# Reordering one pipelined delta-rule stage: which engine does what, and when

**Trace summary.** One profiled execution on the slowest core, in us unless ns is written; L12 is line 12 of the kernel. 1 busy time (PEld: TensorE's weight loads), 2 busy tenths in 40 slices (PEclk: granted clock), 3 DMA queues, 4 the chain that ended last, 5 costly groups with the idle time before them and its releaser, 6 DMA issues. The chain is left out here.

```text
span 4768.5 us, 104428 instructions
## 1 busy us (share of the span) xinstructions
PE 4072.2 (85%) x45031; PEld 2470.0 (52%) x45090; DVE 2336.5 (49%) x4106; ACT 1674.7 (35%) x2632; POOL 1302.4 (27%) x1755
## 2 busy tenths in 40 slices
PE   7789759999974875878899869999999999999869
PEld 3333555555542743435745536666555665555646
DVE  5943244445553234343132246666666666666541
ACT  2047222121120111323111145555655555555432
POOL 2000110000015042230000035555555555555412
PEclk9689759999986985888899878999999998999879
DMA  1000000000021420000100000000000000000000
GB/s 46 1 1 1 28 25 1 10 10 0 11 82 41 153 89 26 0 0 23 54 0 0 6 10 8 9 8 8 10 11 8 10 8 8 8 8 8 6 14 18
DMA packets 37963, 91.85 MB, mean 19 GB/s; under 512 B 6992, under 2 KB 27251, under 8 KB 33998
## 3 DMA queue, kind: packets, MB, share of 16 engines
q1 hardware_dynamic: 27150, 69.45, 4.3%
q0 software_dynamic: 6144, 11.62, 0.8%
q10 hardware_dynamic: 4224, 4.19, 0.3%
HBM read 69.96 MB, written 20.45 MB: 19 GB/s over the span
## 5 line engine op out<-in xcount | busy, mean ns | idle before, releaser
L2503 PE MATMUL ps<-h_normT,h_w 128*128 128x512 f32 (+1 forms) x1008 | 441.0, 544 | 69.2 <-DVE h_xx L3091 62.5
L3025 DVE SCALAR_TENSOR_TENSOR h_cv<-h_raw,h_cw,h_cv 128x1023 f32<-128x1023 f32 (+2 forms) x288 | 384.2, 1335 | 20.0 <-ACT h_cv L2852 18.9
L3169 DVE SCALAR_TENSOR_TENSOR h_st<-h_st,d_gcs,ps 128x64 f32<-128x64 f32 x448 | 122.5, 274 | 386.6 <-PE ps L2800 386.6
L2400 POOL TENSOR_TENSOR h_gm<-h_gm,h_tmp 128x15 f32<-128x15 f32 (+7 forms) x480 | 265.2, 552 | 37.6
L2851 ACT ACTIVATE h_raw<-ps 128x512 f32<-128x512 f32 x192 | 114.1, 594 | 447.5 <-PE ps L2503 446.8
L2503 PEld LDWEIGHTS ps<-h_normT,h_w 128*128 128x128 f32 x1008 | 171.2, 197 | 174.6 <-issue 157.1
L837 PE MATMUL ps<-a_probT,a_v 128*128 128x512 f32 x512 | 227.6, 603 | 0.8 <-DVE a_probT L975 0.8
L1965 PE MATMUL ps<-h_normT,e_wgu 128*128 128x512 f32 (+1 forms) x448 | 204.4, 600 | 4.5 <-DMA e_wd<-in_e_wd 3.4
L2399 POOL TENSOR_TENSOR h_tmp<-h_gm 128x15 f32<-128x15 f32 (+7 forms) x480 | 188.9, 394 | 65.0 <-DVE h_gm L3078 29.9
L1124 POOL MEMSET r_zero<- 128x2048 f32 x1 | 1.8, 1804 | 728.0 <-POOLq L54 728.0
L2800 PEld LDWEIGHTS ps<-h_st,h_mT 64*64 64x64 f32 x1792 | 91.2, 134 | 196.7 <-issue 192.3
(11 more groups left out here) (538 smaller groups left out, 9489.2 us busy)
## 6 DMA issues: line engine op xcount, KB each, us to landing
m_wgu<-in_m_wgu SPq DMA_DIRECT2D x8, 1408.0 KB
h_w<-in_d_w SPq DMA_DIRECT2D x48, 128.0 KB
m_wd<-in_m_wd SPq DMA_DIRECT2D x8, 704.0 KB
m_rows_in<-r_zero SPq DMA_DIRECT2D x4, 1024.0 KB
e_xe<-m_rows_in SPq DMA_DIRECT2D x8, 512.0 KB
m_rows_out<-e_y ACTq DMA_DIRECT2D x8, 512.0 KB
e_wgu<-in_e_wgu SPq DMA_DIRECT2D x1, 3520.0 KB
a_t_raw<-in_t_w SPq DMA_DIRECT2D x4, 768.0 KB
```

Source lines behind the costliest of these rows:

```text
L2400: c.link(pool.tensor_tensor(target, target, part, ALU.subtract))
L2503: last = pe.matmul(ps[:, PROJ[m], lo:hi], w[:, kind, k, :], hT[:, k, b * S + tb * BANK + lo:b * S + tb * BANK + hi], start=(k == 0), stop= ...
L3025: dve.scalar_tensor_tensor(out=d, in0=raw[:, kind, 0:S - back], scalar=tap(pr, kind, TAPS3 - 1 - back), in1=d, op0=ALU.mult, op1=ALU.add). ...
```

**Starting point.**

| | us |
|---|---|
| time, median of 3 | 4737.97 |
| profiled execution, its own time | 4770.52 |
| its span in the profile | 4768.5 |
| TensorE busy in the span | 4072.2 (85%) |
| VectorE busy | 2336.5 (49%) |
| ScalarE busy | 1674.7 (35%) |
| GpSimd busy | 1302.4 (27%) |
| TensorE busy from 2800 to 4560 us, where the units run | 1607.67 of 1760.00 |

**Reference program.**

```python
def step(Sstate, xs):
    q_t, k_t, v_t, g_t, b_t = xs
    Sstate = Sstate * jnp.exp(g_t)[..., None, None]
    kv = jnp.einsum('bhk,bhkv->bhv', k_t, Sstate)
    delta = (v_t - kv) * b_t[..., None]
    Sstate = Sstate + k_t[..., :, None] * delta[..., None, :]
    o_t = jnp.einsum('bhk,bhkv->bhv', q_t, Sstate)
    return (Sstate, o_t)
...
var = jnp.mean(o * o, -1, keepdims=True)
o = o * lax.rsqrt(var + EPS) * norm_weight * jax.nn.sigmoid(z)
return o.reshape(Bsz, Sl, VDIM) @ w_out.T
```

**Modification.** GpSimd multiplies the output by its gate (`gated`) ahead of the other work of a step; ScalarE copies both output halves first and squares them later. The third of the four quarters that feed the substitution is copied by VectorE, and ScalarE copies the other two before its second part of evictions. VectorE transposes and gathers before the pT additions instead of after them. The convolutions are moved: one out of the key side, the next unit's to the states from q = 9 on. TensorE does the second half of the key products and the decay sums ahead of the second value product. The two halves of the last output product move behind the small inverse products, each by itself, and a piece of the projection takes the first one's place.

```diff
 # GpSimd
@@ sided
                 pool.wait_ge(sub, SUBS * (f[0] + 1))
+                if f[0]:
+                    pool.wait_ge(wk, 2 * f[0])
@@ step
+                if t:
+                    gated(t)
                 if f:
                     scaled(f)
                 if t:
                     squares(t)
                 if f:
                     last_quarter(f, t)
-                if t:
-                    gated(t)
-                if f:
                     solve(f)
 # TensorE
@@ key_side
                     key_products(f, 0)
+                if f:
+                    hold(k_ev, 3 * f[0] + 3)
+                    key_products(f, 1)
+                    pe.wait_ge(at_d, 2 * f[0] + 1)
+                    decay_upto(f)
                 if t:
                     hold(sqo_d, 2 * n)
                 values_and_keys(1)
-                if f:
-                    hold(k_ev, 3 * f[0] + 3)
-                    key_products(f, 1)
                 key_sums(0)
                 key_sums(1)
-                if f:
-                    pe.wait_ge(at_d, 2 * f[0] + 1)
-                    decay_upto(f)
@@ states, beside(c)
-                        inverse_z(f, (lambda k: project(p, 5, k)) if p else None)
-                    if c == 12:
-                        if t:
-                            pe.wait_ge(xa, 4 * n + 3)
-                        if f:
-                            inverse_zt(f, (lambda k: out_part(t, 3, 0) if k == 0 else None) if t else None)
-                        elif t:
-                            out_part(t, 3, 0)
+                        inverse_z(f, (lambda k: project(p, 5, k) if k < 3 else None) if p else None)
+                    if c == 12 and f:
+                        inverse_zt(f, (lambda k: project(p, 5, 3) if k == 0 else None) if p else None)
                     if c == 13:
                         if f:
                             inverse_below(f)
                         if t:
+                            pe.wait_ge(xa, 4 * n + 3)
+                            out_part(t, 3, 0)
+                    if c == 14:
+                        if f:
+                            inverse_above(f)
+                        if t:
                             out_part(t, 3, 1)
-                    if c == 14 and f:
-                        inverse_above(f)
 # ScalarE
@@ compacted
-                for r in range(3):
+                for r in range(2):
                     act.activation(y[quarter(r), :, :], nT[quarter(r), :, side(r)], ACT.Copy).then_inc(nc_d, 1)
@@ step
                 if t:
-                    outputs(t, 0)
+                    outputs(t)
                 if f:
-                    key_squares(f)
+                    key_squares(f, (0,))
                 if t:
-                    outputs(t, 1)
+                    output_squares(t, 0)
                 if f:
+                    key_squares(f, (1,))
                     decays(f)
+                if t:
+                    output_squares(t, 1)
                 parts(0)
+                if f:
+                    compacted(f)
                 parts(1)
...
                 for g in range(2):
-                    if f and g == 1:
-                        compacted(f)
                     act.wait_ge(wk, 2 * n + g + 1)
@@ outputs(t, a), split into outputs(t) and output_squares(t, a)
+                if t[0]:
+                    act.wait_ge(y_p, 4 * t[0])
+                for a in range(2):
+                    act.wait_ge(o_p, NC3 * t[0] + NC3)
+                    act.activation(chunks(o[:], a), outs(a), ACT.Copy).then_inc(o_d, 1)
 # VectorE
+            def third_quarter(f):
+                dve.wait_ge(nt_d, 2 * f[0] + 2)
+                dve.tensor_copy(y[quarter(2), :, :], nT[quarter(2), :, side(2)]).then_inc(nc2_d, 1)
@@ diagonals
-                dve.wait_ge(nc_d, 3 * (n + 1))
+                dve.wait_ge(nc_d, 2 * (n + 1))
+                dve.wait_ge(nc2_d, n + 1)
@@ step
                     decayed_pairs(f, 0)
-                    convolve(f, 6)
                     decayed(f, 1)
                     decayed_pairs(f, 1)
+                    third_quarter(f)
+                    diagonals(f)
+                    gather(f)
                 for g in range(2):
...
-                if f:
-                    diagonals(f)
-                    gather(f)
                 for q in range(NC3 - 1):
...
-                    if f and q in (1, 2):
-                        convolve(f, q + 6)
+                    if f and q in (1, 2, 3):
+                        convolve(f, q + 5)
...
-                    if f and q == 8:
+                    if f and q == 7:
                         for k in range(2):
                             scatter(f, k)
...
-                    if f and q == 14:
+                    if f and q == 13:
                         below(f)
-                    if p and q in (3, 5, 6, 9, 10, 12):
-                        convolve(p, (3, 5, 6, 9, 10, 12).index(q))
+                    if p and q in (9, 10, 11, 12, 14):
+                        convolve(p, (9, 10, 11, 12, 14).index(q) + (q > 11))
+                    if p and q == 11:
+                        convolve(p, 3)
```

More of the change, by code:

```diff
@@ L2267, in heads3 @@
                  "sqvr", "bepd", "kev", "vev", "seg", "decd", "dbd", "egp", "egx", "qed", "qsqd", "kk", "ntd", "atd",
-                 "ncd", "nc3d", "xtd", "nqd", "ndd", "sub", "xmd", "xdd", "nx", "yd", "y4d", "xy", "xd", "tt", "xtx", "uwp", "wd", "ud", "wk", "mtd", "ptd",
+                 "ncd", "nc2d", "nc3d", "xtd", "nqd", "ndd", "sub", "xmd", "xdd", "nx", "yd", "y4d", "xy", "xd", "tt", "xtx", "uwp", "wd", "ud", "wk", "mtd", "ptd",
                  "sp", "sd", "loc", "op", "od", "sqod", "sqa", "msp", "lnd", "rsd", "rz", "ond", "yp", "xa")
@@ L2271, in heads3 @@
          sqv_r, bep_d, k_ev, v_ev, seg, dec_d, db_d, eg_p, egx, qe_d, qsq_d, kk, nt_d, at_d,
-         nc_d, nc3_d, xt_d, nq_d, nd_d, sub, xm_d, xd_d, nx, y_d, y4_d, xy, x_d, tt, xtx, uw_p, w_d, u_d, wk, mt_d, pt_d,
+         nc_d, nc2_d, nc3_d, xt_d, nq_d, nd_d, sub, xm_d, xd_d, nx, y_d, y4_d, xy, x_d, tt, xtx, uw_p, w_d, u_d, wk, mt_d, pt_d,
          s_p, s_d, loc, o_p, o_d, sqo_d, sqa, ms_p, lnd, rs_d, rz, on_d, y_p, xa) = (ph.sem(n) for n in names)
@@ L2857, in gate_logits, with key_squares @@
                 act.activation(zs[:, b, half(tb)], ps[:, GATE[tb], :], ACT.Sigmoid).then_inc(zv, 1)
-            def key_squares(f):
+            def key_squares(f, some=range(2)):
                 n = f[0]
-                for a in range(2):
+                for a in some:
                     act.wait_ge(k_ev, 3 * n + 1) if a else act.wait_ge(trk, n + 1)
@@ L2993, in step, with outputs, output_squares @@
                     inverse_pieces(f)
[L2995 to L3002, removed]
+            outs = lambda a: ps[:, C3 + a, :].rearrange("p (j n) -> p j n", n=CH3)
+            chunks = lambda v, a: v.rearrange("p (j a n) -> p a j n", a=2, n=CH3)[:, a]
+            def outputs(t):
+                if t[0]:
[3 more added lines that the diff above has]
+                    act.activation(chunks(o[:], a), outs(a), ACT.Copy).then_inc(o_d, 1)
+            def output_squares(t, a):
+                act.wait_ge(o_p, NC3 * t[0] + NC3)
+                act.activation(chunks(sqo, a), outs(a), ACT.Square).then_inc(sqo_d, 1)
             def end(t):
-                outputs(t, 0)
-                outputs(t, 1)
+                outputs(t)
+                for a in range(2):
+                    output_squares(t, a)
                 logs(t)
@@ L3173, in step @@
                         decayed_queries(f)
-                    if f and q in (1, 2):
-                        convolve(f, q + 6)
+                    if f and q in (1, 2, 3):
+                        convolve(f, q + 5)
                     if t and q in (4, 5):
                         gate(t, q - 4)
[L3178 to L3181, removed]
-                    if f and q == 8:
+                    if t and q in (6, 8, 11):
+                        add(t, (6, 8, 11).index(q))
+                    if f and q == 7:
                         for k in range(2):
@@ L3188, in step @@
                         masked(f)
-                    if t and q == 11:
-                        add(t, 2)
                     if f and q in (12, 13):
                         refined(f, q - 12)
-                    if f and q == 14:
+                    if f and q == 13:
                         below(f)
-                    if p and q in (3, 5, 6, 9, 10, 12):
-                        convolve(p, (3, 5, 6, 9, 10, 12).index(q))
+                    if p and q in (9, 10, 11, 12, 14):
+                        convolve(p, (9, 10, 11, 12, 14).index(q) + (q > 11))
+                    if p and q == 11:
+                        convolve(p, 3)
                 if f:
```

**After the run.** The kernel now needs 1.6% less time.

| | before | after |
|---|---|---|
| time, median us | 4742.39 (4 runs, 4736.49 to 4759.59) | 4667.97 (4 runs, 4661.22 to 4673.76) |
| ratio after / before | | 0.9837 (95%: 0.9807 to 0.9867) |
| profiled execution, its own time / span | 4770.52 / 4768.5 | 4668.31 / 4666.6 |
| 31 unit intervals, first to last xT copy | 1703.98 | 1647.91 |
| one unit | 54.97 | 53.16 |

The account below looks back on a forecast made before the run. The prediction took TensorE to set the delta-rule stage's pace, standing still once per unit for GpSimd's substitution. Removed waits of 95 us, minus 31 us of new waits, plus 40 us from the clock, gave 104 us saved: 4634 us (4560 to 4712).

Parts of the forecast that it names:

- 95 us of waits removed: TensorE in the delta-rule stage: waits for the scattered block inverses (62.5 us) and for a small copy (32.6 us) both go.
- 31 us of new waits: TensorE before the second value product, waiting for decayed products and late evictions, plus one delayed state update: 1.0 us per unit.
- 40 us given back by the clock: TensorE's granted clock falls after the wait, costing near 3.9 us per unit; fewer waits return about a third.
- the mechanism: GpSimd's substitution: earlier start and fewer convolutions inside gain about 4 us per unit, more than the 2.1 us mean wait.
- what stood in the way: Gating (2.50 us) and late transpose ahead of GpSimd's solve: with these out of the way it starts about 1.8 us earlier.
- two convolutions fewer inside the solve: GpSimd's substitution in each unit: two fewer convolutions run inside it, counted at 1 us each.
- the copy's wait: TensorE at the inverse product above the diagonal: the 32.6 us wait is covered by half an output product.
- The strongest way to the other side: Key products: new waits of 4 us per unit, 124 us, no clock return, near 4767 us; slower by over 0.5%: chance 0.07.

**Why the prediction was right, and where its terms were off.**

The forecast was 4634 us (4560 to 4712), from 95 us of waits removed, 31 us of new waits, and 40 us given back by the clock. Measured were 4667.97 us, a ratio of 0.9837 (0.9807 to 0.9867): the right direction, inside the range, with about 70% of the forecast gain.

**The main cause is the earlier substitution.** With the convolutions, the gating, the transpose and the scatter put back in their old places and everything else of the change kept, TensorE waited 61.1 us again for the scattered inverses (62.5 us in the kernel before), and the kernel ran at 1.0066 of the time of the kernel before (0.9837 with the whole change); the units took 1722.4 us instead of 1647.9. From the other side, the units took 1681.0 us with the output product alone moved, and 1626.7 us with all of the change but the new order of the key side. The forecast had the mechanism: the solve, which is GpSimd's substitution, was to be done about 4 us earlier, and the spread inverse is written 4.5 us earlier in the unit (30.11 us after the unit's last copy instead of 34.64), with 2.8 us to spare.

The forecast named the gating, right ahead of the solve, and the transpose behind the pT additions as what stood in the way. In the kernel before, the transpose came last: GpSimd was through with the gating and still waited 29.9 us in all, 0.9 us per unit, for the blocks that VectorE gathers behind its transpose.

```profile
L2399 POOL TENSOR_TENSOR h_tmp<-h_gm 128x15 f32<-128x15 f32 (+7 forms) x480 | 188.9, 394 | 65.0 <-DVE h_gm L3078 29.9
```

With the transpose moved, the gating would probably have come next, by about 1 us: from the last quarter's write to the end of the gating and of the write behind it GpSimd took 3.1 us in one unit of the kernel before, and in one unit of the new kernel the solve starts 1.95 us after that write. This is an estimate; no run moved one of the two alone, so their shares are open.

**The convolutions had the right price and the wrong reason.** In the forecast, two convolutions fewer inside the solve, 1 us each, were to shorten it. In the traces 3.0 instead of 4.9 of them overlap with it in each unit, and it took 14.83 us instead of 16.61. But with only the convolutions put back it met 3.0 of them as well, took 14.50 us, and the wait did not return: there the solve started 1.7 us earlier than in the kernel before, and was over before the later convolutions began. What the moved convolutions gave was VectorE's time between state updates; with them back, TensorE waited 28.1 us for state updates, and the units took 28.6 us more.

A solve step that meets a convolution does take longer: in the kernel before, the subtraction of 28 columns took 1.28 us on average with a convolution beside it (30 times) and 0.24 us without one (32 times). The Trainium skill, "SBUF — State Buffer", section "Who interferes with whom", says that a VectorE instruction with two SBUF inputs contends with a GpSimd instruction that reads SBUF; the trace agrees.

**The term that failed is the copy's wait.** The forecast said that half an output product covers it and so all 95 us go. The waits went, 94.2 to 0.5 us in the stage, but TensorE did not get 32 us for the copy's. It now stops within the runs of small products instead: its waits without any releaser there rose from 8.2 to 30.0 us. With this part alone on the kernel before they rose to 30.1 us, and idle time fell by 11.8 us where 31.7 were removed. In that kernel the units took 23.0 us less in all (ratio 0.9918).

**The waits of the key side were sized right, but they are not all of its price.** New waits of 31 us were forecast, for the decayed products, the late evictions and one delayed state update; 35.4 us came, for the key rows (19.9), the second evictions (12.5) and the decayed products (3.0), and the state updates came in time (3.3 us of waits). With the old order of the key side on the new kernel they vanished and a wait of 44.0 us for the pT additions took their place, so that idle time was 5.8 us more; but TensorE was busy 27.0 us less, at nearly the same half-clock time, and the units took 21.3 us less. In the ratios the two kernels could not be told apart. In the profiled executions the new order is a cost, not a part of the gain: with it gone, the inverses still came in time, with 0.56 us to spare.

**The clock gave back more than forecast, and busy time of another kind took most of it away.** The forecast was that a third of the clock's loss comes back, 40 us. TensorE spent 135.8 instead of 277.2 us of the stage at half clock (the lower level, 1.2 GHz), about half of it, and its busy time fell by 23.4 us. In either kernel, over the 29 units between the first and the last, which have the same work, a unit's busy time rises by 0.42 us with each us at half clock (a straight line through the units of each trace). By this estimate 141.4 us less at half clock are worth 59 us. But the same lines give a unit that never falls to half clock 48.8 us of busy time in the new kernel and 47.7 us in the one before, 1.1 us more, or 34 us over the stage. With the old order of the key side the new kernel has 48.0 us there, so most of this is the key side's; why its products take longer is not shown.

Half-clock stretches followed both waits in the kernel before: 108.6 us began behind the wait for the scattered inverses and 163.8 us around the wait for the copy. In the new kernel they are 3.4 and 112.6 us. With the output product alone put back they were 3.4 and 157.0 us, with it alone moved 126.3 and 92.2 us. So each part of the change removed half-clock time around its own wait.

The sum as measured in the stage: 93.7 us of waits removed, 35.4 us new in the key side, 21.8 us of waits for no releaser, and 3.8 us of other waits, which leaves 32.7 us of idle time; with 23.4 us of busy time that makes 56.1 us. The time fell by 74 us against the four runs of the kernel before that were made with it, and would have fallen by 63 to 65 us against the medians of that kernel's 26 later runs. So part of the difference of 18 us may be the spread of the kernel before (4717.59 to 4759.59 us over all its runs); the rest was not located.

**The strongest way to the other side**, new waits of 4 us per unit in the key products and nothing back from the clock, did not come: the new waits were 1.1 us per unit. Another way lay nearer. The scatter now stands ahead of a state update in VectorE's order, and with the substitution late and the scatter early TensorE waited 109.2 us for the state, and the kernel ran at 1.0276 of the time before.

**What to carry to other kernels.**

When the busiest engine waits for a chain on another engine, look first for work that stands in that chain's way without belonging to it (here two additions on VectorE, and next to them a gating on GpSimd); here the inverses came 4.5 us earlier in each unit. A consumer in an in-order engine may be moved ahead only as far as the chain's slack goes: with 2.8 us to spare the early scatter was free (3.3 us of waits for the state in the whole stage), without them it held up the state chain and cost more than the wait it replaced. And before a wait is counted as gain, ask what the engine would run into next; here 57 of the 94 us removed came back as other waits. Busy time is compared at equal clock: here 23 us less of it hid an estimated 59 us from the clock and 34 us of slower work.

**What the runs showed of the hardware.**

TensorE seems to run out of instructions. In the small products (32x32, 64 of them in 0.75 us where they go fastest) it stops in the middle of a straight run, at another place in each unit, with no semaphore between. TensorE's part of the timeline of the kernel after:

```profile
3144.61 0.79 PE L2492 MATMUL ps<-h_xx,h_nT 32*32 32x32 f32 x38
...
3146.64 0.25 PE L2492 MATMUL ps<-h_xx,h_nT 32*32 32x32 f32 x1 [1.24 <-issue]
```

The trace also records the blocks of 16 KB that the instruction queue fetches (5.88 MB in 359 packets over the whole kernel). The last block ahead of this stop had landed at 3145.25, 1.39 us before the restart. All 40 stops of more than 0.25 us in these products in the stage end between 1.21 and 1.61 us after a block has landed, while only 7% of all TensorE's starts in the stage lie between 1.2 and 1.6 us after one; blocks never follow each other by less than 3.26 us. That TensorE waits for its instructions there is inferred from this; no run changed the instruction stream alone. The Trainium skill, "Runtime: NRT & Kernel Launch", section "Instruction fetch mechanics", says that engines fetch in blocks of 16 KiB through a queue of their own, which agrees with the trace, and that this is mostly hidden; if the inference is right, it is not hidden in these products, and costs 30 us of a stage of 1648.

Half clock costs TensorE nearly its full price, even where it falls on small products: work that goes with the clock would lose 0.5 us with each us at half clock, and a unit of this stage loses 0.42 us by the estimate above. The durations of single products show less of it. In the stage of the kernel before, the profile gives the 32x32 products of line 2491 237 ns at half clock and 193 ns at full (1.23 times), the 64x64 products of line 2521 314 and 219 ns (1.43 times), and the 64x512 products of line 2542 1090 and 612 ns (1.78 times).
